# Mixture-of-experts stage of a ViT block: from slot table and gathers to scatters in batches

### Which function is being tuned?

```python
# x: 64 images; 36 patches of 16x16 each, D = 128, one class token in front: T = 64*37 = 2368 tokens
h = concat([cls, patches @ w.T + b])
h = h + attention(layernorm(h))          # 8 heads over 37 tokens, softmax, bias per key
xt = layernorm(h).reshape(-1, 128)
v1, i1 = top_k(xt @ g1, 2);  w1 = softmax(v1)                          # 2 of 8 groups
v2, i2 = top_k(einsum('td,gde->tge', xt, g2), 2);  w2 = softmax(v2)    # 2 of 8 experts in each
y = relu(xt @ W1[g, e] + b1[g, e]) @ W2[g, e] + b2[g, e]               # 128 -> 256 -> 128
out = h + sum over groups and experts of c1[t, g] * c2[t, g, e] * y[t, g, e]    # 4 of 64 per token
```

### What was edited?

The tokens are routed in five batches of 3 or 4 tiles: rows, picks, ranks and weights of one batch, then of the next. The normalized row is written four times into a staging tile, beside each copy the number of the pick and its weight, and GpSimd scatters the 128 rows of each pick to DRAM, into a fixed region for each expert (19 x 128 rows of 130 words each), behind what earlier batches put there. After the last batch VectorE computes where each block of 64 rows begins, and SyncE writes 64 rows of filler behind the last row of each of the 64 experts. The slot table, its one-hot operations and products are gone. In the expert stage SyncE reads two block addresses per tile and loads two blocks; ScalarE scales the output by the pick's weight; GpSimd scatters it to the row of its pick, and filler rows are out of bounds. TensorE takes both second-layer weights from VectorE's copy, so VectorE copies 514 words for both experts. The ring has 8 slots instead of 6, and the loops are unrolled. At the end SyncE loads the four outputs of each token as whole rows, GpSimd adds them in two steps, and VectorE adds the sum. In attention GpSimd no longer copies the normalized tokens; the values come from four products of 64 rows instead of two of 128.

```diff
+RING = 8
+BATCHES = (0, 3, 7, 11, 15, TILES)
...
         bias_dram = nc.dram_tensor("bias_dram", [IMAGES, SPLITS, HEADS, TOK], BF16, kind="Internal").ap()
-        xn_dram = nc.dram_tensor("xn_dram", [TP, D], F32, kind="Internal").ap()
-        y_dram = nc.dram_tensor("y_dram", [SLOTS, D], F32, kind="Internal").ap()
+        x_dram = nc.dram_tensor("x_dram", [FILL + HALF, ROW], F32, kind="Internal").ap()
+        y_dram = nc.dram_tensor("y_dram", [PICKED, D], F32, kind="Internal").ap()
...
                     load_bias(p // QUAD + 2)
                 sp.dma_start(w[:, p * piece:(p + 1) * piece], w_dram[:, p * piece:(p + 1) * piece]).then_inc(S["w_loaded"], 16)
-            per_store = -(-TILES // XN_STORES)
-            for k in range(XN_STORES):
-                a, b = k * per_store, min(TILES, (k + 1) * per_store)
-                sp.wait_ge(S["xn_kept"], b)
-                sp.dma_start(xn_dram[a * P:b * P].rearrange("(i p) d -> p i d", p=P), xn_row[:, a:b]
-                             ).then_inc(S["xn_stored"], 16)
-            with sp.Fori(0, EXPERT_TILES // RING, 1) as turn:
-                j = turn * RING
-                for r in range(RING):
-                    sp.wait_ge(S["y_done"], j + r + 1 + 2)
-                    sp.dma_start(y_dram[ds((j + r) * P, P)], y_sb[:, r]).then_inc(y_stored[r], 16)
-            for j in range(EXPERT_TILES // RING * RING, EXPERT_TILES):
-                sp.wait_ge(S["y_done"], j + 1 + 2)
-                sp.dma_start(y_dram[j * P:(j + 1) * P], y_sb[:, j % RING]).then_inc(y_stored[j % RING], 16)
+            sp.wait_ge(S["tiles_known"], 1)
+            for e in range(EXPERTS):
+                _, first = nc.values_load_multi_w_load_instructions(
+                    fill_base[0:1, e:e + 1], engines=(sp.engine,), min_val=0, max_val=FILL - HALF,
+                    skip_runtime_bounds_check_because="an expert has at most T of its CAP rows")
+                sp.dma_start(x_dram[ds(first[0], HALF)], fill[:, :]).then_inc(S["filled"], 16)
+            sp.wait_ge(S["spare_filled"], 16)
+            sp.wait_ge(S["filled"], 16 * EXPERTS)
+            for b in (len(batches) - 2, len(batches) - 1):
+                sp.wait_ge(dispatched[b % 2], 16 * sent(b))
+            for j in range(EXPERT_TILES):
+                slot = j % RING
+                if j >= RING:
+                    sp.wait_ge(y_scattered[slot], j // RING * 16)
+                first = pair_of(sp, tile_base, j, FILL)
+                for x in range(2):
+                    sp.dma_start(xg[x * HALF:(x + 1) * HALF, slot], x_dram[ds(first[x], HALF)]).then_inc(x_got[slot], 16)
+            for r in range(RING):
+                sp.wait_ge(y_scattered[r], 16 * scatters_to(r))
             rows = out.rearrange("b s d -> (b s) d")
-            with sp.Fori(0, (TILES - 1) // 2, 1) as turn:
-                i = turn * 2
-                for r in range(2):
-                    sp.wait_ge(S["acc_done"], i + r + 1)
-                    sp.dma_start(rows[ds((i + r) * P, P)], acc[:, r]).then_inc(out_stored[r], 16)
-            sp.wait_ge(S["acc_done"], TILES)
-            sp.dma_start(rows[(TILES - 1) * P:T], acc[0:LAST, 0]).then_inc(out_stored[0], 16)
+            picks = y_dram.rearrange("(t k) d -> t k d", k=PICKS)
+            def load_y(i):
+                n = P if i < TILES - 1 else LAST
+                sp.dma_start(y_got[0:n, i % GOT], picks[i * P:i * P + n]).then_inc(y_loaded[i % GOT], 16)
+            for i in range(GOT):
+                load_y(i)
+            for i in range(TILES):
+                n = P if i < TILES - 1 else LAST
+                sp.wait_ge(S["acc_done"], i + 1)
+                sp.dma_start(rows[i * P:i * P + n], acc[0:n, i % 2]).then_inc(out_stored[i % 2], 16)
+                if i + GOT < TILES:
+                    sp.wait_ge(S["pair_added"], i + 1)
+                    load_y(i + GOT)
             sp.wait_ge(out_stored[0], 16 * (TILES // 2 + 1))
             sp.wait_ge(out_stored[1], 16 * (TILES // 2))
...
+            def dispatch(b):
+                i0, i1 = batches[b]
+                if b >= 2:
+                    pool.wait_ge(dispatched[b % 2], 16 * sent(b - 2))
+                g.iota(rows4[:, b % 2, 0:i1 - i0, :, D].bitcast(I32), pattern=[[P * PICKS, i1 - i0], [1, PICKS]],
+                       base=i0 * P * PICKS, channel_multiplier=PICKS).then_inc(S["ids_placed"], 1)
+                pool.wait_ge(S["ids_placed"], b + 1)
+                pool.wait_ge(S["slots_ready"], b + 1)
+                for i in range(i0, i1):
+                    n = P if i < TILES - 1 else LAST
+                    for k in range(PICKS):
+                        g.indirect_dma_start(x_dram, bass.IndirectOffsetOnAxis(pos_i[0:n, i, k:k + 1], 0),
+                                             rows4[0:n, b % 2, i - i0, k], None).then_inc(dispatched[b % 2], 16)
+            for b in range(len(batches)):
...
+                pool.wait_ge(dispatched[b % 2], 16 * sent(b))
+            pool.wait_ge(S["tiles_known"], 1)
...
+            link(ins)
+            g.tensor_tensor(call, call, c_prod, ALU.add).then_inc(S["c_ready"], 1)
             for j in range(EXPERT_TILES):
...
-                    pool.wait_ge(S["x_turned"], j - RING + 1)
-                g.indirect_dma_start(xg[:, slot], None, xn_dram, bass.IndirectOffsetOnAxis(slot_token[:, j:j + 1], 0)
-                                     ).then_inc(gathered[slot], 16)
-            for r in range(RING):
-                pool.wait_ge(y_stored[r], 16 * stores_of(r))
+                pool.wait_ge(S["y_done"], j + 1)
+                g.indirect_dma_start(y_dram, bass.IndirectOffsetOnAxis(xg[:, slot, D:D + 1].bitcast(I32), 0),
+                                     y_sb[:, slot], None, bounds_check=PICKED - 1, oob_is_err=False
+                                     ).then_inc(y_scattered[slot], 16)
             for i in range(TILES):
-                r = i % FETCHED
-                if i >= FETCHED:
-                    pool.wait_ge(S["acc_done"], i - FETCHED + 1)
-                for k in range(PICKS):
-                    g.indirect_dma_start(y_got[:, r, k], None, y_dram,
-                                         bass.IndirectOffsetOnAxis(pos_i[:, i, k:k + 1], 0)).then_inc(y_fetched[r], 16)
+                pool.wait_ge(y_loaded[i % GOT], 16 * (i // GOT + 1))
+                if i >= 2:
+                    pool.wait_ge(S["acc_done"], i - 1)
+                n = P if i < TILES - 1 else LAST
+                g.tensor_tensor(y_pair[0:n, i % 2], y_got[0:n, i % GOT, 0:2], y_got[0:n, i % GOT, 2:4], ALU.add
+                                ).then_inc(S["pair_added"], 1)
+                pool.wait_ge(S["pair_added"], i + 1)
+                g.tensor_tensor(y_sum[0:n, i % 2], y_pair[0:n, i % 2, 0], y_pair[0:n, i % 2, 1], ALU.add
+                                ).then_inc(S["sum_added"], 1)
...
+                if 0 <= j - 2 < n:
+                    k = j - 2
+                    if k >= RING:
+                        act.wait_ge(y_scattered[k % RING], 16 * (k // RING))
+                    act.wait_ge(S["y_mm"], k + 1)
+                    s.activation(y_sb[:, k % RING], bank[4 + k % 2][:, 0:D], ACT.Copy,
+                                 scale=xg[:, k % RING, D + 1:D + 2]).then_inc(S["y_done"], 1)
+            for j in range(EXPERT_TILES + 2):
+                expert(j)
...
                                  start=True, stop=True)
+                if 2 <= p < PAIRS + 2:
+                    pe.wait_ge(S["pT_done"], p)
+                if 1 <= p < PAIRS + 1:
+                    for a in range(2):
+                        for o in range(2):
+                            last = t.matmul(bank[2][o * WIDE:(o + 1) * WIDE, a * D:(a + 1) * D], tokens(p - 1, a),
+                                            wp[:, C_V:C_V + D], start=True, stop=True)
...
-                    pe.wait_ge(S["x_ready"], j)
+                if j < n:
+                    pe.wait_ge(x_got[j % RING], 32 * (j // RING + 1))
+                    t.transpose(bank[j % 2][:, 0:P], xg[:, j % RING, 0:D], ident[:, :]).then_inc(S["x_turned"], 1)
+                if 0 <= j - 1 < n:
+                    k = j - 1
+                    pe.wait_ge(S["x_ready"], k + 1)
...
-                    pe.wait_ge(S["last_relu"], j)
+                if 0 <= j - 2 < n:
...
+                    pe.wait_ge(S["last_relu"], k + 1)
+                    if k >= 2:
+                        pe.wait_ge(S["y_done"], k - 1)
                     for half in range(2):
                         for x in range(2):
-                            w2 = (w_now[:, (slot - 2) % 3, 1, W1_COLS + half * D:W1_COLS + (half + 1) * D] if x else
-                                  w[:, ds(e[0] * W_COLS + W1_COLS + half * D, D)])
-                            last = t.matmul(bank[4 + slot % 2][x * HALF:(x + 1) * HALF, 0:D],
-                                            hidT[:, slot % 2, half, x * HALF:(x + 1) * HALF],
```

(251 more changed lines are left out.)

423 lines of the change are left out of this document (124 added, 299 removed).

### What did one profiled run look like?

The page is one execution under the profiler, slowest core; times in us unless marked ns, Lnnn a source line. Parts: engine busy times, 40 slices in busy tenths (PEclk is TensorE's granted clock), DMA queues, the critical chain, the costliest instruction groups (busy, mean ns, idle before and its releaser), DMA issues.

```text
span 538.4 us, 13567 instructions
## 1 busy us (share of the span) xinstructions
PE 357.2 (66%) x4073; PEld 245.3 (46%) x4074; DVE 295.3 (55%) x905; ACT 219.7 (41%) x771; POOL 276.6 (51%) x346
## 2 busy tenths in 40 slices
PE   3999699999778004449888888888888842222210
PEld 2666367777545000326666666666656621111110
DVE  0334466767466899846656656566565612332332
ACT  0433556666466100635555555555555531011000
POOL 5085775556012507046555545555455147777773
PEclk9999999999955555558999999999999975555555
DMA  8700058767302000013222223222235312222221
GB/s 316 264 6 2 4 198 297 220 209 227 119 24 58 12 0 0 0 21 83 70 73 73 72 73 70 73 71 72 73 69 73 52 47 66 67 62 65 68 65 41
DMA packets 34375, 46.54 MB, mean 86 GB/s; under 512 B 7440, under 2 KB 26064, under 8 KB 34352
## 3 DMA queue, kind: packets, MB, share of 16 engines
q1 hardware_dynamic: 28528, 34.30, 20.2%
q0 software_dynamic: 5824, 11.94, 10.3%
HBM read 36.70 MB, written 9.52 MB: 86 GB/s over the span
## 4 chain that ended last, share of the span: by engine, by line
PE 56%; POOL 16%; issue 12%; DVE 10%; ACT 4%; DMA 1%; POOLq 0%; ACTq 0%; DVEq 0%
POOL arena L571 13%; PE bank L898 13%; PE bank L886 12%; PE bank L879 5%; PE bank L729 4%; PE bank L773 3%; PE bank L788 3%; PE bank L793 2%; PE bank L807 2%; PE bank L825 2%; PE bank L781 1%; PE bank L777 1%; PE bank L801 1%; ACT arena L667 1%; DVE arena L1113 1%
## 5 line engine op out<-in xcount | busy, mean ns | idle before, releaser
L560 POOL DMA_INDIRECT arena<-xn_dram,arena x106 | 100.5, 948 | 106.9 <-PE bank L879 81.3
L684 ACT ACTIVATE arena<-bank,arena 128x64 f32<-128x64 f32 x318 | 77.0, 313 | 66.8 <-PE bank L886 66.0
L571 POOL DMA_INDIRECT arena<-y_dram,arena x76 | 72.4, 953 | 38.5 <-issue 22.8
L898 PE MATMUL bank<-w,arena 128*64 x424 | 69.2, 285 | 27.7 <-issue 27.4
L1155 DVE COPY arena<-bank 128x128 f32<-128x128 f32 x106 | 31.0, 293 | 80.3 <-PE bank L879 80.3
L886 PE MATMUL bank<-arena 128*64 128x64 f32 x1696 | 73.8, 230 | 0.0
L1162 DVE COPY arena<-w 128x258 f32 x212 | 73.1, 385 | 0.3 <-issue 0.3
L898 PE MATMUL bank<-arena 128*64 128x128 f32 x424 | 69.9, 286 | 0.0
L886 PEld LDWEIGHTS bank<-arena 128*64 128x64 f32 x1696 | 59.2, 139 | 13.0 <-issue 0.4
L898 PEld LDWEIGHTS bank<-w,arena 128*64 128x64 f32 x424 | 43.9, 137 | 41.9 <-issue 41.5
L1185 DVE SCALAR_TENSOR_TENSOR arena<-arena 128x128 f32<-128x128 f32 x76 | 27.1, 356 | 63.4 <-DMA arena<-y_dram,arena 56.8
(11 more groups left out here) (173 smaller groups left out, 651.3 us busy)
## 6 DMA issues: line engine op xcount, KB each, us to landing
w<-w_in SPq DMA_DIRECT2D x32, 514.0 KB, 4.2
w<-patches_in SPq DMA_DIRECT2D x8, 864.0 KB, 5.7
y_dram<-arena SPq DMA_DIRECT2D x106, 64.0 KB
arena<-xn_dram,arena POOLq DMA_INDIRECT x106
arena<-y_dram,arena POOLq DMA_INDIRECT x76
out<-arena SPq DMA_DIRECT2D x18, 64.0 KB
xn_dram<-hT SPq DMA_DIRECT2D x3, 320.0 KB, 2.5
wp<-small_in SPq DMA_DIRECT2D x1, 385.0 KB, 3.8
```

Of the source, the lines that this page charges most:

```text
L560: g.indirect_dma_start(xg[:, slot], None, xn_dram, bass.IndirectOffsetOnAxis(slot_token[:, j:j + 1], 0)).then_inc(gathered[slot], 16)
L571: g.indirect_dma_start(y_got[:, r, k], None, y_dram, bass.IndirectOffsetOnAxis(pos_i[:, i, k:k + 1], 0)).then_inc(y_fetched[r], 16)
L684: last = s.activation(hidT[:, before, half, x * HALF:(x + 1) * HALF], bank[2 + before][:, col:col + HALF], ACT.Relu, bias=w_now[:, (slot - ...
L898: last = t.matmul(bank[4 + slot % 2][x * HALF:(x + 1) * HALF, 0:D], hidT[:, slot % 2, half, x * HALF:(x + 1) * HALF], w2, start=(half == 0 ...
```

### What were the times without the change?

| | before |
|---|---|
| median of 3 runs | 539.72 us |
| profiled execution, its time / its span | 540.09 / 538.4 us |
| busy share of the span: PE, DVE, ACT, POOL | 66, 55, 41, 51% |
| chain that ended last: PE, POOL, issue, DVE | 56, 16, 12, 10% |
| granted TensorE clock, mean | 0.813 |

### Did it help?

Change in run time: +11.2%.

The changed kernel takes 599.98 us (median of 4 runs, 599.43 to 602.33) against 539.71 us before: a ratio of 1.112, 95% interval 1.108 to 1.115. It is slower by 60 us.

What follows compares the result with a forecast made beforehand. Three stages in sequence, paced before the change by VectorE's routing chain, TensorE in the expert stage and GpSimd's gathers in the tail. 539.7 + 83 (routing) - 18 (expert stage) - 58 (tail) gave about 546 us, range 515 to 580.

Steps and rivals of the forecast that it cites:

- the likelier side: The whole kernel gets slower, chance 0.55, against 0.38 for faster and 0.07 for within 0.3%.
- The tail: Last stage, after the expert outputs: 1.75 us for each of 19 tiles plus 11 us, 44 instead of 102, gain 58.
- The batches: Routing stage: VectorE's chain of some 45 linked operations runs five times, about 25 us a batch with its rows, 125 in all.
- The fills: End of routing: 64 fills by SyncE, one after the other, about 0.6 us each, 40 us with landing.
- The expert stage: Expert outputs: TensorE loses its reads of expert numbers, VectorE copies more; 1.65 us a tile instead of 1.82, gain 18.
- routing: From the first row copy to the first expert output: 181 us instead of 98, a loss of 83.
- totals: Routing stage, between the last batch and the fills: 7 us.

### Why was the prediction right in direction and wrong in size?

The prediction was 546 us, 515 to 580, slower with a chance of 0.55; the kernel takes 600, which is slower as the likelier side said but outside the range. The main cause of the loss is that the change puts two long strings of small instructions on SyncE's queue, and both lie on the path that sets the end: 64 fills (63.2 us with the last landing, 48 of them after the last row scatter has landed) and 212 block loads that set the pace of the expert stage (1.95 us a tile, 1.80 before from first to last store). With eight addresses read per register load and half of the fills issued by ScalarE, and nothing else of the change undone, the kernel took 528.4 us: 72 us less than with the change as it was, and 2.1% less than the kernel before.

- **The tail was right in its sum.** Forecast: 44 us for the tail instead of 102, from 1.75 us for each of 19 tiles and 11 us around them. Measured from the last output sent: 41.8 instead of 104.7. The output stores start 1.46 us apart, and 15.5 us lie around them, so the two parts were off against each other by some 5 us each. What carries it is what was forecast: TensorE's chain runs at 1.55 us a tile, and the landing of an output store, which frees one of two accumulators, makes up 47% of the chain there (mostly 1.8 to 2.6 us each). GpSimd's 76 gathers at 1.26 us each were 95 of the old tail's 104.7 us.
- **The batches were right.** Forecast: 25 us for each batch, 125 in all, as a smaller operation hardly gets cheaper. Measured: 24.7 us for four tiles and 22.0 for three, 120.6 in all. Three linked operations took 0.68 us on 32 elements where they had taken 1.05 us on 152, so a smaller operation did get a third cheaper; the 25 us held all the same. With four batches instead of five the kernel took 585.6 us and routing 12.9 us less, so about half of a batch's time is a fixed cost, and 2.9 us come with each tile.
- **The fills were named, and mis-sized.** The prediction saw 64 fills by SyncE in a row on the path, at about 0.6 us each, 40 us in all. They come every 0.96 us and the stretch is 63.2 us long, 23 us more. The 0.33 us for a DMA came from stores of 128 rows of 512 bytes; a DMA of 64 rows of 520 bytes takes 0.474 us to issue. The read of an address takes 0.26 us, about what the forecast had left for it (0.27); small address instructions with the gaps between them take the remaining 0.23, for which it had no term. That issue alone set this: with half of the fills on ScalarE's queue, two strings of 32 ran at the old pace side by side, first to last start fell from 60.7 to 30.2 us, and the kernel took 567.0 us. The Trainium skill, "DMA: Bandwidth & Descriptors", section "Rules for kernel authors", says that spreading DMAs over the queues of several engines only saves the sequencer's issue time, as they share the same DMA engines; the trace agrees, since issue time was all there was to save with the DMA engines 18% busy.
- **The expert stage failed.** "The expert stage loses TensorE's reads but VectorE copies more; I estimate 1.65 us a tile, a gain of 18." TensorE's 27.4 us of "issue" did go, but the step looked for the pace among TensorE and VectorE and never put SyncE's new work into the race: a read of two addresses (0.475 us, the median) and two DMAs of 0.47 us with their address instructions make about 1.8 us, and some DMAs of up to 1.44 us bring it to the 1.95 measured; SyncE waited 0.3 us over all the loads. The stage became 16 us longer instead of 18 shorter. With eight addresses in one read, for the tiles as for the fills, an output came every 1.64 us and the kernel took 551.8 us. That this is the forecast 1.65 is luck: TensorE still waited for loads there, 28.5 us of 172.3, and the loads of a tile still took SyncE some 1.4 us.
- **The sum.** Against the forecast, routing is 21 us longer (fills +23, from there to the first output +1, batches and totals -4, rounded), the expert stage 34 longer, attention 2 longer (no term of the forecast; TensorE was busy 132.9 us up to there instead of 129.1, which fits its added products for the values, though no run took that change alone) and the tail gained 5 more: +52, which leads from 546 to 598, within 2 us of the measured time.

So the scatters did what the design is for: all but the last batch's hide behind VectorE, the last batch's run beside the fills until 293 us, and the tail lost 63 us. The price was paid by the engine that has no arithmetic and no share in the busy table.

The Trainium skill, "Perfetto Trace Analysis", section "What 'DMA-bound' means", names this case: a kernel can be bound by the issuing engine's sequencer, whose track is then solid DMA slices that stand for descriptor generation and not for data movement. The trace agrees: SPq, SyncE's queue, has 37% of the chain while the DMA engines' mean busy share in the expert stage is 23%. But 11 of the 37 points are reads of addresses into registers, which are no DMA slices.

### What carries over to other kernels?

Give the queue that issues DMAs a line in the sum like any other engine: instructions per tile times their duration, with the register reads and the address instructions, and compare it with the pace of the stage. Before moving dynamic loads onto one queue, read several addresses with one register load and see whether an idle engine can issue a part. A string of DMAs that depends on a late result, and that everything after it waits for, costs its full issue time however small its data is.

### What did the runs show of the hardware that was not expected?

- A DMA of 64 rows of 520 bytes takes longer to issue on SyncE (0.474 us for the fills, 0.468 for the loads) than one of 128 rows of 512 bytes (0.332). A fill with a fixed address, early in the kernel, took 0.585 us, which speaks against the register as the reason, though it is a single one; whether it is the row's length or its bytes wasn't tried.
- On SyncE a register read of one address took 0.263 us (median of 64, in the string of fills) and one of two addresses 0.475 us (median of 106, in the expert stage, 0.46 to 0.61). The Trainium skill, "DMA: Bandwidth & Descriptors", section "Latency and other measured facts", gives about 600 ns as the floor of this read; both medians lie below it, and the measurement decides.
- A read of eight addresses took 0.526 us in the string of fills and 0.525 us in the expert stage (medians of 8 and 27): twice that of one address and a tenth more than that of two, whatever else ran beside it. So the reads of a queue can be made cheap by the block.
